# Axial attention: gated attention and combined maxima in PSUM, row statistics moved, and the softmax shift as one 512-column product per strip

**Trace summary.** How to read it: one execution, slowest core, us unless ns; L and a number is a source line. 1 busy time by engine, 2 the same in 40 slices (tenths; PEclk the granted TensorE clock), 3 DMA queues, 4 the chain that set the end, 5 groups by cost and what they waited for, 6 DMA issues and landing times.

```text
span 316.0 us, 10754 instructions
## 1 busy us (share of the span) xinstructions
PE 272.8 (86%) x4194; PEld 221.6 (70%) x4194; DVE 271.8 (86%) x542; ACT 197.5 (62%) x288; POOL 203.0 (64%) x179
## 2 busy tenths in 40 slices
PE   2678677898989898989899998989898989997965
PEld 1556565676868686877787787868686878786854
DVE  1498977499999999999999999999999997787685
ACT  0102456876777777777777867787777777873530
POOL 8105448999697878778796959595959675350000
PEclk9997999999999999999999999999999999998999
DMA  5960000056575748382838383847565565757001
GB/s 168 294 161 0 1 4 0 2 135 152 115 185 123 169 112 205 75 203 74 204 75 203 75 203 84 195 104 175 124 156 143 137 164 128 177 122 180 19 19 52
DMA packets 34601, 38.84 MB, mean 123 GB/s; under 512 B 4880, under 2 KB 21904, under 8 KB 34576
## 3 DMA queue, kind: packets, MB, share of 16 engines
q1 hardware_dynamic: 33168, 37.77, 50.2%
q10 hardware_dynamic: 1408, 0.72, 0.8%
HBM read 4.92 MB, written 4.19 MB: 29 GB/s over the span
## 4 chain that ended last, share of the span: by engine, by line
DVE 37%; PE 36%; issue 13%; ACT 7%; DMA 3%; POOL 1%; DVEq 1%; ACTq 0%; SPq 0%; POOLq 0%
DVE row_max L692 9%; PE work_a L905 6%; DVE neg_max L702 5%; PE sum_ps L1003 5%; PE score_ps L971 5%; PE sum_ps L1029 5%; PE attn_ps L1018 5%; DVE ln_stats L674 4%; ACT xt L439 3%; DMA x_sb<-in_x 3%; DVE gated L724 3%; PE score_ps L989 2%; DVE max_cols L699 2%; PE work_a L892 2%; ACT probs L481 2%
## 5 line engine op out<-in xcount | busy, mean ns | idle before, releaser
L692 DVE TRANSPOSE_TENSOR_REDUCE row_max<-score_ps 128x32 bf16<-128x1024 f32 x64 | 75.7, 1220 | 7.6 <-PE score_ps L961 5.4
L481 ACT ACTIVATE probs<-score_ps,exp_scale 128x1024 f32<-128x1024 f32 x64 | 67.8, 1111 | 16.1 <-PE score_ps L989 14.9
L385 POOL TENSOR_TENSOR qk_part<-qk,qk_part 128x512 f16<-128x512 f32 x56 | 70.1, 1273 | 10.1 <-ACT qk_part L456 8.9
L730 DVE TENSOR_TENSOR og<-gated,inv_sb 128x512 f32<-128x512 f32 x32 | 45.7, 1427 | 0.6
L381 POOL TENSOR_TENSOR xt_lo<-xt,xt_cut 128x512 fp32r<-128x512 f32 x14 | 18.3, 1310 | 26.3 <-PE work_a L905 25.0
L1003 PE MATMUL sum_ps<-probs,sum_cols 128*32 128x128 f32 x992 | 33.9, 278 | 0.0
L456 ACT CAST qk_part<-qk 128x512 f16<-128x512 f32 x56 | 33.3, 620 | 0.9
L1018 PE MATMUL attn_ps<-probs,v_sb 128*32 128x128 f32 x992 | 33.6, 277 | 0.0
L1029 PE MATMUL sum_ps<-wo_sb,og 128*128 128x128 f32 x240 | 33.4, 282 | 0.1
L971 PE MATMUL score_ps<-stack 128*128 128x128 f16 x448 | 30.8, 222 | 0.4 <-ACT probs L481 0.3
L452 ACT COPY qk<-work_b 128x512 f32<-128x512 f32 x28 | 16.4, 587 | 22.6 <-PE work_b L905 22.6
(11 more groups left out here) (155 smaller groups left out, 614.1 us busy)
## 6 DMA issues: line engine op xcount, KB each, us to landing
stack<-qk_part SPq DMA_DIRECT2D x224, 128.0 KB, 2.4
out<-y_sb SPq DMA_DIRECT2D x32, 128.0 KB, 1.9
x_sb<-in_x SPq DMA_DIRECT2D x7, 512.0 KB, 8.2
x_sb<-in_x SPq DMA_DIRECT2D x2, 256.0 KB, 5.9
w_sb<-in_L_conv_Wkv ACTq DMA_DIRECT2D x1, 256.0 KB, 7.2
w_sb<-in_L_conv_Wq ACTq DMA_DIRECT2D x1, 128.0 KB, 6.5
w_sb<-in_L_conv_Wg ACTq DMA_DIRECT2D x1, 128.0 KB, 7.0
wo_sb<-in_L_conv_Wo ACTq DMA_DIRECT2D x1, 128.0 KB, 6.8
```

Of the source, the lines that this page charges most:

```text
L385: nc.gpsimd.tensor_tensor(qk_part[:, b, 2 * j + 1, g], qk[:, g, j], qk_part[:, b, 2 * j, g], ALU.subtract).then_inc(qk_lo, 1)
L481: nc.scalar.activation(probs[:, pb, HALVES[half]], score_ps[:, HALVES[half]], ACT.Exp, scale=exp_scale[:, 1:2]).then_inc(probs_sb, 1)
L692: nc.vector.tensor_reduce(row_max[:, quads, 0:SUM_BLOCKS], score_ps[:, quads].rearrange("p r k (c t) -> p r (k c) t", c=SUB), AX.X, ALU.ma ...
L730: nc.vector.tensor_tensor(og[:, pb], gated[:], inv_sb[:], ALU.mult).then_inc(og_sb, 1)
```

**Starting point.**

| what | before |
|---|---|
| median of three runs | 319.27 us |
| profiled execution, its time | 317.87 us |
| its span | 316.0 us |
| mean granted clock of TensorE | 0.989 |
| TensorE busy | 272.8 us (86%) |
| VectorE busy | 271.8 us (86%) |
| ScalarE busy | 197.5 us (62%) |
| GpSimd busy | 203.0 us (64%) |
| VectorE busy from 100 to 200 us | 95.26 us |
| TensorE busy from 100 to 200 us | 92.46 us |
| GpSimd busy from 100 to 200 us | 78.76 us |
| GpSimd idle ahead of xt_lo (line 381), from 100 to 260 us, released by TensorE's work_a | 20.8 us in 10 waits |

**Reference program.**

```python
xn = (x - mu) * rsqrt(var + 1e-5) * ln_g + ln_b      # x here: group norm of the input
q = split_heads(xn @ Wq) * 32 ** -0.5
k, v = split_heads of xn @ Wkv
attn = softmax(einsum('bhid,bhjd->bhij', q, k), axis=-1)
o = einsum('bhij,bhjd->bhid', attn, v)
gates = sigmoid(xn @ Wg + bg)
result = input + (o * gates) @ Wo + bo
```

**Modification.** The gated attention is written back into the PSUM tile it came from, and the multiplication by the inverses reads it there; TensorE's next attention product now waits for that multiplication. The combined maxima are kept in PSUM. They are masked into 16 blocks of 32 columns (512 columns) in place of 4 (128 columns), so that the shift is one product with a block of ones per strip (4 products of 512 columns) in place of 16 products of 128 columns with a selecting matrix. On VectorE the row statistics go to the end of the step, one step earlier than before, and their combination goes ahead of the combined maxima. On GpSimd the group norm goes ahead of xt_lower.

```diff
-        rowsel = sb("rowsel", [P, QUADS, PAIR * HG, P], BF16)
...
-        sub_mask = sb("sub_mask", [P, SUB])
-        max_cols = sb("max_cols", [P, DIM_HEAD])
-        neg_max = sb("neg_max", [P, P], BF16)
+        max_mask = sb("max_mask", [P, SUM_BLOCKS])
+        shift_ones = sb("shift_ones", [P, P], BF16)
+        ident_cols = sb("ident_cols", [P, SUM_BLOCKS])
+        neg_max = sb("neg_max", [P, HEAD_ROWS * P], BF16)
...
-        gated = sb("gated", [P, HG, PT])
...
+        max_cols = sum_ps[:, 1, 0:DIM_HEAD]
...
                 residual(it)
-                if has_second(it):
+                if is_int(it) and it == 0:
+                    xt_lower(2, 0)
+                if has_fourth(it):
+                    group_norm(it + 4, b)
+                if has_second(it) and from_step(it, 1):
                     xt_lower(it + 2, b)
                 if has_third(it):
                     layer_norm(it + 3, 1 - b)
-                if has_fourth(it):
-                    group_norm(it + 4, b)
...
                 nc.vector.tensor_tensor(
-                    neg_max[:].rearrange("p (c l) -> p c l", c=SUB),
-                    max_cols[:].rearrange("p (a l) -> p a l", a=1).to_broadcast([P, SUB, DIM_HEAD]),
-                    sub_mask[:].rearrange("p (c a) -> p c a", a=1).to_broadcast([P, SUB, DIM_HEAD]),
+                    neg_max[:].rearrange("p (c l) -> p c l", c=SUM_BLOCKS),
+                    max_cols.rearrange("p (a l) -> p a l", a=1).to_broadcast([P, SUM_BLOCKS, DIM_HEAD]),
+                    max_mask[:].rearrange("p (c a) -> p c a", a=1).to_broadcast([P, SUM_BLOCKS, DIM_HEAD]),
                     ALU.mult).then_inc(negmax_sb, 1)
...
-                nc.vector.scalar_tensor_tensor(gated[:], gate_t[:, b, :, tok], 1.0, source[:], ALU.add,
+                nc.vector.scalar_tensor_tensor(source[:], gate_t[:, b, :, tok], 1.0, source[:], ALU.add,
                                                ALU.mult).then_inc(attn_gated, 1)
 
-            def divide_by_sums(pair, pb):
+            def divide_by_sums(pair, pb, gated=attn_ps):
...
             def step(it, b):
...
+                if has_third(it):
+                    dve.wait_ge(ln_bn, 2 * it + 7)
                 gate_attention(it - 1, 1 - b, 0)
-                combine_max(2 * it)
-                if has_second(it):
-                    cut_xt(it + 2)
-                if has_third(it):
-                    ln_stats_of(it + 3, 1 - b)
-                    dve.wait_ge(ln_bn, 2 * it + 7)
-                divide_by_sums(2 * it - 2, 0)
                 if has_third(it):
                     ln_combine(it + 3, 1 - b)
                     ln_variance(it + 3, 1 - b)
+                combine_max(2 * it)
+                divide_by_sums(2 * it - 2, 0)
+                if has_second(it):
+                    cut_xt(it + 2)
...
                 divide_by_sums(2 * it - 1, 1)
+                if has_fourth(it):
+                    ln_stats_of(it + 4, b)
...
             def shift(pair):
 
                 pe.wait_ge(negmax_sb, pair + 1)
-                for k in range(HEAD_ROWS):
-                    for r in range(QUADS):
-                        rows = slice(r * DIM_HEAD, (r + 1) * DIM_HEAD)
-                        done = nc.tensor.matmul(score_ps[:, r, k], rowsel[rows, r, k], neg_max[rows, :], start=False,
-                                                stop=True, skip_group_check=True)
-                        if k == HEAD_ROWS - 1 and r % 2:
-                            done.then_inc(score_done[r // 2], 1)
+                for r in range(QUADS):
+                    rows = slice(r * DIM_HEAD, (r + 1) * DIM_HEAD)
+                    done = nc.tensor.matmul(score_ps[:, r].rearrange("p k t -> p (k t)"), shift_ones[rows, :],
+                                            neg_max[rows, :], start=False, stop=True, skip_group_check=True)
+                    if r % 2:
+                        done.then_inc(score_done[r // 2], 1)
...
                 if to is attn_ps and (not is_int(pair) or pair >= 1):
-                    pe.wait_ge(attn_gated, pair)
+                    pe.wait_ge(og_sb, pair)
```

More of the change, by code:

```diff
@@ L314, in _ @@
             nc.gpsimd.memset(minus_half[:], -0.5)
-            nc.gpsimd.memset(rowsel[:], 1.0)
+            nc.gpsimd.memset(shift_ones[:], 1.0)
             nc.gpsimd.memset(turn_ident[:], 0.0)
@@ L322, in _ @@
                                         consts_zeroed, 1)
-            nc.gpsimd.affine_select(out=rowsel[:], in_=rowsel[:], compare_op=ALU.is_ge, fill=0.0, base=0,
-                                    pattern=[[-DIM_HEAD, QUADS], [-SUB, HEAD_ROWS], [0, P]],
-                                    channel_multiplier=1).then_inc(consts_zeroed, 1)
             nc.gpsimd.affine_select(out=turn_ident[:], in_=turn_ident[:], compare_op=ALU.not_equal, fill=1.0,
@@ L330, in _ @@
                                     pattern=[[GC, GROUPS_GN], [0, GC]], channel_multiplier=-1).then_inc(consts_ready, 1)
[L331 to L334, removed]
             def w_lower(n, cols):
@@ L655, in _ @@
             dve.wait_ge(ident_ready, 1)
-            nc.vector.reduce_sum(max_cols[:, 0:SUB], ident[:].rearrange("p (n c) -> p c n", c=SUB), AX.X).then_inc(
+            nc.vector.reduce_sum(ident_cols[:], ident[:].rearrange("p (n c) -> p c n", c=SUM_BLOCKS), AX.X).then_inc(
                 mask_rdy, 1)
@@ L665, in _ @@
             dve.wait_ge(mask_rdy, 1)
-            nc.vector.tensor_scalar(sub_mask[:], max_cols[:, 0:SUB], -1.0, None, ALU.mult).then_inc(mask_rdy, 1)
+            nc.vector.tensor_scalar(max_mask[:], ident_cols[:], -1.0, None, ALU.mult).then_inc(mask_rdy, 1)
             def ln_stats_of(it, b):
@@ L698, in combine_max @@
                 dve.wait_ge(max_ps, pair + 1)
-                nc.vector.reduce_max(max_cols[:], turned_max.rearrange("p (n l) -> p l n", n=SUB),
+                nc.vector.reduce_max(max_cols, turned_max.rearrange("p (n l) -> p l n", n=SUB),
                                      AX.X).then_inc(max_cols_rdy, 1)
@@ L808, in first_step @@
                 ln_variance(3, 1)
+                ln_stats_of(4, 0)
             def step(it, b):
@@ L845, in _ @@
             gate_attention(last, lb, 1, last_attn)
-            divide_by_sums(2 * last + 1, 1)
+            divide_by_sums(2 * last + 1, 1, last_attn)
             add_residual(last, 0, 0, attn_ps[:, 0])
@@ L1070, in _ @@
             transpose_max(0)
-            pe.wait_ge(consts_ready, 2)
             shift(0)
```

**After the run.** The edit saved 1.5% of the run time.

The changed kernel takes 314.47 us (median of four runs, 313.79 to 315.31) against 319.07 us in the same comparison. The ratio is 0.985, with a 95% interval of 0.981 to 0.989. The forecast was 300 us.

What follows compares the result with a forecast made beforehand. VectorE was taken to bind, with TensorE 1.09 us behind. TensorE's 1.09 us plus about 0.1 us twice from the shift, 1.3 us a step, gave 18 us over 14 steps, perhaps 1 us at the ends: 300 us, between 294 and 309.

Steps and rivals of the forecast that it cites:

- VectorE bound the kernel, and its two long operations were long because of GpSimd: Middle step: VectorE binds; multiplication (1.65 us) waits for GpSimd over SBUF, expected 0.67 from PSUM; mask 1.32 us, expected 0.65.
- This takes over 3 us a step out of VectorE's part: VectorE, each step: shorter multiplication, mask and moved statistics remove over 3 us, far more than TensorE's 1.09 us.
- The operand in PSUM and the moved statistics both help: VectorE: PSUM operand saves 1.0 us twice a step; statistics, 0.87 us, go where VectorE waits for TensorE anyway.
- The attention product does not stand for the multiplication: TensorE's next attention product now waits for the multiplication, which was to end about 1 us before it is needed.
- TensorE gives back 1.09 us a step: TensorE's waits for VectorE, 0.81 us before turning the maxima and 0.28 us before the shift, vanish each step.
- the sentence that GpSimd and ScalarE have room: Other engines in the step: GpSimd and ScalarE have room, and the group norm fills GpSimd's wait for TensorE.
- The shift takes 0.1 us less twice a step: TensorE's shift, 0.40 us in 16 products, takes about 0.1 us less twice a step as four overlapping long products.
- Fourteen steps, and 1 us at the ends: Whole kernel: the saving of 1.3 us a step holds over 14 steps, 18 us, and perhaps 1 us at the ends.
- The sum: Whole kernel: TensorE's 1.09 us and the shorter shift make 1.3 us a step, 18 us over 14 steps.

**Why the prediction was wrong.**

The main cause of the measured outcome, 314.47 us against 319.07 where 300 was forecast: the change took VectorE off the path and gave TensorE back its 1.09 us in one half of the step, but in the other half TensorE then ran into ScalarE, which had been just in time before, and lost 0.43 us again. The step fell by 0.66 us, from 16.58 to 15.92, and that in ten steps and not in fourteen. With one ScalarE cast moved behind the exponentials, the changed kernel's step fell further to 15.49 us and the kernel took 308.2 us; the same move in the kernel before did not shorten the step (16.62 us against 16.58; 319.97 against 320.01 us). The changed kernel with the cast moved is still 8 us above the forecast; the rest of the miss is the number of steps and the shift, below.

Point by point:

- **VectorE bound the kernel, and its two long operations were long because of GpSimd.** This held. The multiplication by the inverses went from 1.65 to 0.68 us and the mask of the second half from 1.32 to 0.69 us; 0.67 and 0.65 us had been forecast. In the kernel before, a multiplication with both operands in SBUF took 0.69 us at 266.39 us, where GpSimd was idle, and the mask took 0.29 us where GpSimd was idle (at 199.72 us) and 1.32 us where a GpSimd operation had begun 0.12 us before it (at 207.85 us). In the changed kernel the multiplication at 199.91 us took 0.68 us although a GpSimd operation of 1.28 us started at 199.89 us. With the gated attention back in SBUF alone the multiplication took 1.03 or 1.54 us, according to how much of a GpSimd operation was still to run. The Trainium skill, page "SBUF — State Buffer", section "Who interferes with whom", states that a VectorE instruction with two SBUF inputs contends with a GpSimd instruction that reads SBUF. By that rule, the trace agrees.
- **This takes over 3 us a step out of VectorE's part.** Less, but enough. VectorE's busy time fell by about 1.5 us a step (an estimate: 95.26 us of the 100 from 100 to 200 us at a step of 16.58 us, 90.05 at 15.92), because the statistics only moved, the first mask grew by 0.40 us and the cut of xt by 0.52 us.
- **The operand in PSUM and the moved statistics both help.** Both did, but not where it was expected. With the gated attention back in SBUF alone the kernel took 317.95 us and the step 16.30 us; with the old order put back alone it took 318.68 us and the step 16.28 us, against 15.92. In neither did TensorE wait for the maxima or the mask in the second half again. The first lost its time to a small VectorE operation caught behind GpSimd ahead of the first mask, the second because the attention product now waits for the multiplication. So neither alone accounts for the 1.09 us, and how these are shared out between them and the maxima in PSUM stays open.
- **The attention product does not stand for the multiplication.** This held in the changed kernel: the multiplications end at 200.59 and 208.12 us, and the attention products start at 201.65 and 209.07 us, 1.06 and 0.95 us later; about 1 us had been forecast. It fails with the statistics put back ahead of the multiplication, where that product starts 0.33 us late.
- **TensorE gives back 1.09 us a step.** From one shift to the next, in the half with those two waits, TensorE's time went from 8.50 us (200.85 to 209.35) to 7.41 us (200.43 to 207.84). That is the 1.09 us, and this part held. The step that failed is the sentence that GpSimd and ScalarE have room, for ScalarE: its cost was put at nothing, with no row of what ScalarE does in the one microsecond that moved. Its share of busy time, 62%, did not show it. The shift of the second pair came 1.1 us sooner after the shift before it, ScalarE was then in a cast of 0.62 us, and its exponentials started 0.93 us after the start of the shift in place of 0.43 us (209.35 to 209.78 us before). The scores that overwrite their input waited, and from shift to projection it became 3.55 us from 3.12: 0.43 us a step lost again.
- **The shift takes 0.1 us less twice a step.** It did not. TensorE goes on to the next products 0.33 us after the start of the shift with 16 short products and with 4 long ones, and with the old mask and shift put back alone ten steps took 159.31 us, against 159.35.
- **Fourteen steps, and 1 us at the ends.** Too many. Late in the kernel before, where GpSimd has little left to do and the multiplication takes 0.69 us again, the step from pair 26 to pair 28 took 15.13 us; in the changed kernel it took 15.14. The first steps have other orders and waits. About ten steps gained: 165.65 us went to 159.35, which is 6.3 us and not 18. The ends gave nothing that shows: behind pair 26 it was 50.48 us before and 50.86 after, and up to pair 6 it was 99.87 and 100.83 us in two profiles of the old start and 99.65 to 100.29 us in the three kernels that keep the changed order and the operand in PSUM and had no late start.
- **The sum.** 1.3 us a step by 14 steps was forecast; 0.63 by 10 was measured. Without ScalarE's wait it is 1.0 by 10 (155.67 us against 165.65).
- **The clock.** The forecast had no term for it. The four runs of the changed kernel had mean granted clocks of 0.970 to 0.982 and took 315.31 to 313.79 us, in that order of the clock; the profile of before had 0.989. In later runs the kernel before took 318.45 us at 0.989 and 322.8 us at 0.976. So single executions of one kernel differ by a few microseconds along with the clock. The gain in the kernel's own comparison is 4.6 us; against the later medians of the kernel before, 320.0 and 320.7 us, it would be 5.5 to 6.2 us, and the ten steps alone bear 6.3 us. The clock of the changed kernel's runs, lower than that of the profile before, may hide part of the gain; this was not shown by runs at one clock.

**What to carry to other kernels.**

When one engine is taken off the path, look at the instruction that now starts earlier, and read from the timeline what each of the engines behind it is doing at that moment; a low share of busy time says nothing about one late microsecond. Then reorder that engine's list too: one cast moved was worth more than half again of the gain of the middle steps (3.7 us on top of 6.3). And count the steps that have the wait: here the ends of the pipeline ran without it already. When a part of a change is put back alone, read where its time comes back: here both put-backs lost some 0.37 us a step at a wait that the kernel before did not have at that place.

**What the hardware showed besides.**

VectorE's waiting for GpSimd moved to another operation: the cut of xt reads one operand from SBUF and took 0.42 us in the kernel before (mean of ten, 420 ns) and 0.94 us in the step shown of the changed kernel (mean of ten, 888 ns), where GpSimd's group norm now runs beside it:

```profile
199.89 1.28 POOL L347 TENSOR_TENSOR xg<-xg,gn_row 128x512 f32<-128x512 f32 x1
```

GpSimd's operation ends at 201.17 us, 0.66 us after the cut started. It cost VectorE nothing there, as it waits for the sums next. In the kernel with the gated attention in SBUF the cut started when GpSimd was idle and took 0.41 us, while a VectorE operation of four elements on each partition took 1.25 us beside GpSimd's group norm (0.20 us in the changed kernel). The Trainium skill, page "SBUF — State Buffer", section "Who interferes with whom", says that tensor_scalar is among the operations that can enter a mode which takes the pair of ports shared with GpSimd, when its operands meet that mode's conditions; the 0.42 and 0.94 us agree with that.

TensorE's granted clock differs between executions of the same code. The changed kernel was at the 1.2 GHz level from 40.3 to 50.6 us in its profile, and the score products of the first pair took 2.74 us there for 64; they took 1.76 us in the kernel before at the 2.4 GHz level. None of the other seven profiles had such a stretch there: their clock was 1.00 from 40 to 50 us. Over ten runs one kernel's mean granted clock went from 0.971 to 0.995 and its time from 320.15 to 315.16 us. The Trainium skill, page "TensorE: Matmul & The Clock Gate", section "What's actually happening", says that the same kernel can see its cold products vary from run to run; these runs agree.
